# Source features added by accumulating transpositions, and score rows spread from 32-row groups of the array

### Which function is being tuned?

```python
msg = xl[src] + xr[dst]                       # (edges, 4 heads, 64)
act = jnp.where(msg > 0, msg, 0.2 * msg)
e = jnp.einsum('ehd,hd->eh', act, att)
m = jax.ops.segment_max(e, dst, num_segments=n)
p = jnp.exp(e - m[dst])
denom = jax.ops.segment_sum(p, dst, num_segments=n)
alpha = p / (denom[dst] + 1e-16)
out = jax.ops.segment_sum(alpha[..., None] * xl[src], dst, num_segments=n)
out = out.reshape(n, HID) @ W_up
```

### Which lines change?

The source products carry the transposition flag and still accumulate onto the destination features. The score rows come from 32-row slices of the identity and of the copied scores, where a whole 128-row product with one selected row stood; they are issued in four steps of two blocks (j even and odd), and ScalarE's copies and VectorE's masks follow the new order (heads 0 and 1 of all blocks first, then 2 and 3). The eight sums of the visit before are put between these steps as 4, 2 and 2; the first step of score rows now comes ahead of all sums.

```diff
-                    act.activation(score_r[:, k // HEADS, (k % HEADS) * HT * P:(k % HEADS + 1) * HT * P], banks(ROW_BANK[k % 3]), ACT.Copy)\
+                    i, j = k // NJ, k % NJ
+                    rows = score_r[:, j // 2, :].rearrange("p (h f n) -> p h f n", h=HEADS, f=2)[:, 2 * i:2 * i + 2, j % 2, :]
+                    act.activation(rows, banks(ROW_BANK[k % 3]).rearrange("p (h n) -> p h n", h=2), ACT.Copy)\
...
-                for b in range(2):
-                    dve.wait_ge(bc_copied, 8 * v + HEADS * (b + 1))
-                    rows = score_r[:, b, :].rearrange("p (h n) -> p h n", h=HEADS)
+                for i in range(2):
+                    dve.wait_ge(bc_copied, 8 * v + HEADS * (i + 1))
+                    rows = score_r.rearrange("p b (h n) -> p b h n", h=HEADS)[:, :, 2 * i:2 * i + 2, :]
...
-                                         start=False, stop=(t == HT - 1), skip_group_check=True)
+                                         start=False, stop=(t == HT - 1), is_transpose=True, skip_group_check=True)
...
-            def pe_score_rows(v, first=0, end=2 * HEADS):
-                for k in range(first, end):
-                    b, h = k // HEADS, k % HEADS
-                    if k == 0:
+            def pe_score_rows(v, first=0, end=HEADS):
+                for n in range(first, end):
+                    if n == 0:
                         pe.wait_ge(e_copied, v + 1)
-                    if k >= 3:
-                        pe.wait_ge(bc_copied, 8 * v + k - 2)
-                    o = banks(ROW_BANK[k % 3])
-                    for i in range(2):
-                        row = JP * (2 * b + i) + h
-                        last = pe.matmul(o[:, i * WJ:(i + 1) * WJ], ident_b[:, row:row + 1].broadcast_to((P, P)), e_row_b,
-                                         start=(i == 0), stop=(i == 1), skip_group_check=True)
-                    last.then_inc(bc_ps, 1)
+                    else:
+                        pe.wait_ge(bc_copied, 8 * v + 2 * n - 1)
+                    for f in range(2):
+                        for k in (2 * n, 2 * n + 1):
+                            i, j = k // NJ, k % NJ
+                            rows, row = slice(JP * j, JP * (j + 1)), JP * j + 2 * i + f
+                            last = pe.matmul(banks(ROW_BANK[k % 3])[:, f * WJ:(f + 1) * WJ],
+                                             ident_b[rows, row:row + 1].broadcast_to((JP, P)), e_row_b[rows, :],
+                                             start=(f == 0), stop=(f == 1), skip_group_check=True)
+                            if f == 1:
+                                last.then_inc(bc_ps, 1)
...
-                pe_sums(1 - par, before.v, 0)
-                pe_score_rows(at.v, 0, 3)
-                pe_sums(1 - par, before.v, 1)
-                pe_score_rows(at.v, 3, 2 * HEADS)
+                pe_score_rows(at.v, 0, 1)
+                pe_sums(1 - par, before.v, 0, HT)
+                pe_score_rows(at.v, 1, 2)
+                pe_sums(1 - par, before.v, HT, HT + 2)
+                pe_score_rows(at.v, 2, 3)
+                pe_sums(1 - par, before.v, HT + 2, T)
+                pe_score_rows(at.v, 3, 4)
```

More of the change, by code:

```diff
@@ L957, in dve_mask_rows @@
             def dve_mask_rows(v):
-                for b in range(2):
-                    dve.wait_ge(bc_copied, 8 * v + HEADS * (b + 1))
-                    rows = score_r[:, b, :].rearrange("p (h n) -> p h n", h=HEADS)
-                    dve.tensor_tensor(rows, rows, mask[:, b * HT * P:(b + 1) * HT * P].rearrange("p (h n) -> p h n", h=1)
-                                      .broadcast_to((P, HEADS, HT * P)), ALU.add)
+                for i in range(2):
+                    dve.wait_ge(bc_copied, 8 * v + HEADS * (i + 1))
+                    rows = score_r.rearrange("p b (h n) -> p b h n", h=HEADS)[:, :, 2 * i:2 * i + 2, :]
+                    dve.tensor_tensor(rows, rows, mask.rearrange("p (b h n) -> p b h n", b=2, h=1)
+                                      .broadcast_to((P, 2, 2, HT * P)), ALU.add)
             def dve_sums(at):
@@ L1329, in pe_exponents, with pe_sums @@
                 last.then_inc(z_ps, 1)
-            def pe_sums(par, v, b):
-                pe.wait_ge(wg_ready[b], v + 1)
-                for t in range(b * HT, (b + 1) * HT):
+            def pe_sums(par, v, first, end):
+                for t in range(first, end):
+                    if t % HT == 0:
+                        pe.wait_ge(wg_ready[t // HT], v + 1)
                     last = pe.matmul(ps[:, 7, 0:SUMS], oh_e[par][:, t, :], wgt[:, t, :], start=(t == 0), stop=(t == T - 1))
-                if b == 1:
+                if end == T:
                     last.then_inc(sc_ps, 1)
@@ L1354, in pe_both @@
                 pe_scores(at.v)
-                pe_sums(1 - par, before.v, 0)
-                pe_score_rows(at.v, 0, 3)
-                pe_sums(1 - par, before.v, 1)
-                pe_score_rows(at.v, 3, 2 * HEADS)
+                pe_score_rows(at.v, 0, 1)
[5 more added lines that the diff above has]
+                pe_score_rows(at.v, 3, 4)
             def pe_last(at):
                 pe_exponents(1, at.v)
-                pe_sums(1, at.v, 0)
-                pe_sums(1, at.v, 1)
+                pe_sums(1, at.v, 0, T)
             run_visits(pe, pe_front, pe_both, pe_last)
```

### What did one profiled run look like?

The page is one execution under the profiler, slowest core; times in us unless marked ns, Lnnn a source line. Parts: engine busy times, 40 slices in busy tenths (PEclk is TensorE's granted clock), DMA queues, the critical chain, the costliest instruction groups (busy, mean ns, idle before and its releaser), DMA issues.

```text
span 1820.3 us, 27573 instructions
## 1 busy us (share of the span) xinstructions
PE 1643.6 (90%) x8989; PEld 1162.4 (64%) x9033; DVE 1310.6 (72%) x3739; ACT 440.5 (24%) x760; POOL 466.1 (26%) x466
## 2 busy tenths in 40 slices
PE   3948999999999999997879999998999999999997
PEld 2625666666666666664467877776667676676764
DVE  6655887787787788885637768677777676776864
ACT  0104444444444444441221121111010000000000
POOL 0028666666766666640000000000000000000000
PEclk9979999999999999998899999998999999999999
DMA  5024333333333333322210000132122111101131
GB/s 183 0 77 113 103 104 100 102 101 103 96 92 101 102 99 105 105 72 106 80 47 26 13 26 13 72 112 106 52 93 77 52 55 69 48 30 52 39 108 43
DMA packets 51846, 140.09 MB, mean 77 GB/s; under 512 B 14492, under 2 KB 18076, under 8 KB 51808
## 3 DMA queue, kind: packets, MB, share of 16 engines
q1 hardware_dynamic: 30688, 75.95, 12.3%
q0 software_dynamic: 21120, 63.66, 12.1%
HBM read 127.22 MB, written 12.35 MB: 77 GB/s over the span
## 4 chain that ended last, share of the span: by engine, by line
PE 47%; DVE 2%; PEld 1%; issue 1%; ACT 1%; DVEq 0%; PEldq 0%; DMA 0%; ACTq 0%; SPq 0%
PE ps L1468 14%; PE ps L1450 14%; PE ps L1413 11%; PE ps L1435 3%; PE ps L1385 2%; PE ps L1459 1%; PE ps L1422 1%; DVE arena L1164 1%; DVE arena L1172 1%; PEld ps L1450 1%; PE ps L1394 0%; PEld ps L1435 0%; ACT arena L615 0%; DVE xs L1030 0%; DVE xs L1190 0%
## 5 line engine op out<-in xcount | busy, mean ns | idle before, releaser
L508 POOL DMA_INDIRECT slot<-xl_rows,arena x176 | 205.2, 1166 | 51.1 <-issue 46.8
L1450 PE MATMUL ps<-arena,slot 128*128 (+1 forms) x960 | 212.7, 383 | 2.9 <-ACT arena L666 2.9
L1468 PE MATMUL ps<-slot,arena 128*128 128x512 f32 x480 | 210.1, 596 | 5.6 <-DVE arena L1184 3.2
L508 POOL DMA_INDIRECT arena<-xl_rows,arena x176 | 201.9, 1147 | 49.7 <-issue 45.2
L575 ACT ACTIVATE arena<-ps 128x512 bf16<-128x512 f32 x352 | 181.6, 604 | 126.8 <-PE ps L1316 126.8
L1450 PEld LDWEIGHTS ps<-arena,slot 128*128 128x128 f32 x960 | 183.4, 192 | 28.6 <-issue 3.7
L1334 PE MATMUL ps<-arena 128*128 128x260 f32 x704 | 180.9, 400 | 19.7 <-DVE arena L949 19.7
L1164 DVE SCALAR_TENSOR_TENSOR arena<-arena 128x128 f32<-128x128 f32 x640 | 171.5, 345 | 12.2 <-DMA arena<-comp_rows 8.3
L1334 PEld LDWEIGHTS ps<-arena 128*128 128x128 f32 x704 | 130.7, 195 | 60.2 <-DVE arena L949 41.5
L1468 PEld LDWEIGHTS ps<-slot,arena 128*128 128x128 f32 x480 | 91.7, 191 | 115.4 <-issue 111.3
L1172 DVE SCALAR_TENSOR_TENSOR arena<-arena 128x128 f32<-128x128 f32 x480 | 136.8, 347 | 8.9
(11 more groups left out here) (241 smaller groups left out, 2355.6 us busy)
## 6 DMA issues: line engine op xcount, KB each, us to landing
arena<-comp_rows SPq DMA_DIRECT2D x40, 576.5 KB, 3.7
arena<-in_dst SPq DMA_DIRECT2D x44, 512.0 KB, 4.2
slot<-in_down_t POOLq DMA_DIRECT2D x3, 2048.0 KB, 8.7
slot<-in_up POOLq DMA_DIRECT2D x3, 2048.0 KB, 8.2
comp_rows<-arena SPq DMA_DIRECT2D x10, 576.5 KB, 2.9
xs<-in_x SPq DMA_DIRECT2D x4, 1024.0 KB, 10.6
out<-xs SPq DMA_DIRECT2D x4, 1024.0 KB
arena<-xl_rows,arena POOLq DMA_INDIRECT x176
```

The costliest lines, as they stand in the source:

```text
L508: pool.indirect_dma_start(gath[u][:, t, :], None, xl_dram[:, :], bass.IndirectOffsetOnAxis(ap=idx[u][:, t:t + 1], axis=0)).then_inc(g_in[u ...
L1450: last = pe.matmul(banks(6, 2)[:, j * GT:(j + 1) * GT], dn_s[q][:, k, j * P:(j + 1) * P], hg[:, k, :], start=(k == 0), stop=(k == KD - 1))
L1468: last = pe.matmul(banks(2 + 2 * i + n), v_t[:, b, i * P:(i + 1) * P], up_s[q][:, b, n * 512:(n + 1) * 512], start=(b == 0), stop=(b == EB ...
```

### How long did it take before?

| | |
|---|---|
| time, median of 3 runs (lowest, highest) | 1824.2 us (1816.87, 1824.93) |
| profiled execution: its own time, its span | 1822.24 us, 1820.3 us |
| TensorE, matmuls busy | 1643.6 us (90%) |
| VectorE busy | 1310.6 us (72%) |
| ScalarE busy | 440.5 us (24%) |
| mean granted TensorE clock | 0.975 of full speed |
| L1283 MATMUL (sources), mean of one instruction | 275 ns |
| L1316 MATMUL (score rows) | x704, 275 ns |
| L1334 MATMUL (sums) | x704, 400 ns |
| L575 ACTIVATE (copies of score rows) | x352, 604 ns |
| L961 TENSOR_TENSOR (mask on score rows) | x88, 1224 ns |

### Faster or slower?

Change in run time: +5.0%.

The changed kernel takes 1912.6 us (median of four runs, 1909.1 to 1921.2) against 1824.3 us before: 1.050 times the time, 95% interval 1.046 to 1.055. The profiled execution after took 1921.2 us with a span of 1919.2 us.

A forecast was written before the change was run, and what follows sets the result against it. VectorE's own loop was taken to bound the visits, roughly 700 of 1824 us, with only its waits recoverable. Back 17 us (masks) and 4 (exponents), against 4 lost: net about 17, so 1807 us, range 1792 to 1820.

The forecast's parts named there:

- Most of this is slack: Visit loop: TensorE gains about 1.8 us a visit from transpositions, but the score chain does not start sooner.
- the sum of the prediction: VectorE's waits: 17 us of mask wait and 4 of exponent wait back, against 4 (0.1 a visit) for TensorE idling and later sums.
- The other side: Sums end some 0.6 us late for VectorE every visit, idle time lowers TensorE's clock: 1835 us; slower given 0.06.
- the three waits that the forecast meant to shorten: VectorE's waits in 500 us of visits: 16.2 us before masking, 2.8 for sums, 21.0 for exponents.
- the mask's wait: VectorE before masking score rows: 0.52 us a visit, 23 us over 44 visits, of which 17 were counted back.
- the 17 us: Net gain forecast for the whole kernel, from shorter VectorE waits in the visit loop.
- ScalarE's copies no longer held up: Score-row copies, 604 ns each, no longer wait behind four sums of about 2.0 us; the last should land before the mask needs it.
- the 0.5 to 1 us named: TensorE's further gain per visit if the 32-row score products overlap in pairs.

### Why was the prediction wrong?

1807 us was forecast with gains from shorter waits of VectorE; the kernel took 1912.6. The main cause is TensorE's clock. Through the middle of the visits the granted clock was 0.99 of full speed before and 0.82 after: it stood at half for some 6.6 of a visit's 18.3 us (an estimate from the mean). With products over 128 rows added that nobody reads (fillers), so that TensorE's two new waits are filled, the clock was 0.99 again and the changed kernel took 1824.6 us: 88 us back, to within 0.5% of the kernel before, with more work on the engine and every part of the change in place. The same number of added products, as long but over 32 rows, left the clock at 0.86 and the time at 1904.9 us.

- **"Most of this is slack": the step that failed.** The 1.8 us that transpositions free per visit were counted as neither gain nor loss, since the scores would not start sooner. They didn't, and the time became a wait of TensorE for VectorE's maximum (4.4 us in 500 us before, 55.2 after), with the clock at half speed behind it. The scores and most of the sums run in that stretch: in one visit, from 408 to 426 us of the trace after, four sums took 3.83 us and not 2.03. VectorE then waited 79.8 us in 28 visits for the sums, 2.85 us each, where the sum of the prediction had 0.1.
- **The other side was named, but too small.** Late sums plus a lower clock were put at 0.6 us a visit and 1835 us. A visit grew from some 15.9 to 18.3 us, by 2.4 us. What the forecast missed is the size of the clock's part: the sums themselves run at half speed, so that VectorE waited 2.85 us for them and not 0.6. That late sums in turn lengthen TensorE's next wait for the maximum is not what the trace shows: behind a wait of 3.85 us for the sums, in the visit at 408 us, it was 1.69 us, and 1.85 in that visit itself.
- **Each part costs, and they don't simply add.** On the kernel before, the transpositions alone gave 1850.1 us, the new order alone 1850.2 and the 32-row products alone 1871.0. Taken out of the full change, one at a time, the transpositions are worth 50 us (1862.7 us without them), the order 39 (1873.7) and the 32-row products 14 (1898.7), which is hardly more than the noise. In the 1871.0 us the sums ran at full speed; there TensorE waited for ScalarE to free banks, and the clock fell in every other visit while the destination products ran (4.45 us in place of 2.77). How the loss divides between the two stays open.
- **Filling the time is not enough; with what matters.** Fillers of the same length over 32 of the array's rows left the clock at 0.86 and the kernel at 1904.9 us, though TensorE had hardly any wait left for the maximum (7.1 us). So it isn't idle time as such that decides. The transpositions and the linear scores in four columns, which stand right ahead of the wait, may carry a part of the fall as well; no run here separates a transposition from the wait that it opens. They are not needed for a fall: the new order alone, with neither transpositions nor 32-row products, brought the clock to 0.95 in its fastest run. The Trainium skill, page "TensorE: Matmul & The Clock Gate", section "Part 4: PE-mode transpose", says that the full clock does not engage for transpositions as it does for products; the kernel before with transpositions alone agrees in direction (0.91 against 0.99), but its 44.9 us of waiting for the maximum would do as well, and while the transpositions of the visit at 408 us ran, from 408.5 to 410.4 us, the granted clock was 1.00.
- **The gain was over-counted too.** With the clock held at 0.99 by fillers, the three waits that the forecast meant to shorten came to 43.3 us in 500 us (11.0 for copies, 13.9 for sums, 18.4 for exponents), against 40.0 before. The new order hands the mask's wait to the sums: the first score rows stand ahead of them, and they in turn behind the copied scores. The fillers may add a little to that, but nothing shows the 17 us. The forecast had ScalarE's copies no longer held up behind four sums in their middle; in the new order four sums still stand between the first and the second step of score rows, and ScalarE sat idle there for 3.22 us in the visit at 408 us, against 0.84 behind its first three copies before.
- **What was right.** The transpositions take 1.91 us a visit and not 3.73, as forecast. Four 32-row score products take 0.39 us at full clock where 128-row ones take 0.60, so 0.8 us a visit is saved, within the 0.5 to 1 us named. Both are real and are worth less than the clock that they cost. The mask's wait did fall, from 16.2 to 9.0 us, but not because the copies came sooner: in the visit at 408 us the last copy ended 9.6 us after the copied scores, against 6.9 in the visit at 405 us before. VectorE came later to the mask, out of its wait for the sums.

### What carries over to other kernels?

Time taken off an engine that then waits for another is not free on TensorE: read the granted clock in windows of a microsecond around each wait before counting a shorter product as slack, and look at what runs right behind the wait at half speed. When a change makes TensorE's work lighter and the loop slower, put full-height products that nobody reads into the new gaps; if the granted clock and the time come back together, the clock was the cost. Where order is changed so that one consumer gets its data sooner, name who gets it later.

### What was not expected of the hardware?

- Fillers over 128 rows and fillers over 32 rows, equal in number and in length (16 in 1.92 us), gave 1824.6 and 1904.9 us, at clocks of 0.99 and 0.86.
- A float32 transposition that accumulates is 1.95 times as fast as the product with the identity here (16 in 1.91 us against 3.73). The Trainium skill, same page, section "Terms", has four times for float32, without saying against what; the measurement decides.
- In the visit at 408 us the clock fell at the end of a wait of 1.85 us and stood at half speed from 413 to 423 us, most of it with TensorE busy. With the fillers in that wait alone, and the wait of 0.8 us for the copied scores left empty, the clock was still 0.92.
